# Weight and bias products of two group-normed attention layers placed elsewhere, and the order of the first loads

**Profile.** The page is one execution under the profiler, slowest core; times in us unless marked ns, Lnnn a source line. Parts: engine busy times, 40 slices in busy tenths (PEclk is TensorE's granted clock), DMA queues, the critical chain, the costliest instruction groups (busy, mean ns, idle before and its releaser), DMA issues.

```text
span 376.0 us, 4607 instructions; the slowest of 8 cores (367.7 to 376.0 us)
## 1 busy us (share of the span) xinstructions
PE 342.1 (91%) x1776; PEld 236.4 (63%) x1776; DVE 219.6 (58%) x361; ACT 168.3 (45%) x301; POOL 156.2 (42%) x92
## 2 busy tenths in 40 slices
PE   0699999999799999998889998789999999999994
PEld 0588877898688787886768866454445445433331
DVE  1634779652566687536696356749986786700114
ACT  1313366320252554314584223436446566578820
POOL 1010455500002556000595340844646577598930
PEclk9999999998879999999869999999999999999999
DMA  6910000000000000000000024548300000000011
GB/s 143 313 55 2 1 0 2 1 2 0 0 2 0 0 2 2 2 0 0 2 0 0 2 53 104 125 101 207 87 1 0 2 1 2 0 3 1 2 56 56
DMA packets 6726, 12.48 MB, mean 33 GB/s; under 512 B 1616, under 2 KB 1808, under 8 KB 6704
## 3 DMA queue, kind: packets, MB, share of 16 engines
q1 hardware_dynamic: 6224, 11.64, 11.6%
q0 software_dynamic: 192, 0.39, 0.4%
q10 hardware_dynamic: 288, 0.15, 0.2%
HBM read 4.80 MB, written 1.05 MB: 16 GB/s over the span
## 4 chain that ended last, share of the span: by engine, by line
PE 74%; DVE 19%; ACT 3%; DMA 2%; issue 1%; SPq 0%; POOL 0%; ACTq 0%; DVEq 0%
PE banks L365 31%; PE banks L640 8%; PE banks L651 8%; PE banks L612 5%; PE banks L487 5%; PE banks L658 4%; DVE half_max L1175 4%; DVE half_max L1163 4%; DVE row_max L1067 4%; PE banks L438 3%; DVE full_max L1070 2%; DMA xa<-in_x 2%; PE banks L678 2%; DVE turned L1078 2%; PE banks L381 1%; PE banks L441 1%
## 5 line engine op out<-in xcount | busy, mean ns | idle before, releaser
L1163 DVE TENSOR_REDUCE half_max<-banks 128x1 f32<-128x512 f32 x96 | 59.4, 681 | 19.8 <-PE banks L612 19.8
L365 PE MATMUL banks<-turned,v_hi 128*128 128x512 f32 x192 | 61.7, 403 | 0.0
L920 POOL TENSOR_TENSOR rden<-den,neg_one 128x1 f32<-128x1 f32 x24 | 13.0, 540 | 93.9 <-ACT probs L777 93.8
L640 PE MATMUL banks<-turned 97*128 97x512 f32 x128 | 48.3, 422 | 0.3 <-ACT h L878 0.3
L922 POOL TENSOR_TENSOR probs<-probs,rden 128x1024 f32<-128x1024 f32 x24 | 45.4, 1893 | 1.9
L612 PE MATMUL banks<-turned 96*128 96x512 f32 x96 | 39.7, 418 | 2.6 <-ACT probs3b L857 1.4
L640 PEld LDWEIGHTS banks<-turned 97*128 97x128 f32 x128 | 23.2, 189 | 27.9 <-issue 11.7
L365 PEld LDWEIGHTS banks<-turned,v_hi 128*128 128x128 f32 x192 | 35.9, 193 | 7.6 <-issue 0.7
L777 ACT ACTIVATE probs<-banks,bias 128x1024 f32<-128x1024 f32 x24 | 26.8, 1116 | 29.8 <-DVE bias L1071 25.4
L1078 DVE TENSOR_TENSOR turned<-banks,turned 128x512 fp32r<-128x512 f32 x48 | 31.0, 684 | 13.6 <-ACT turned L783 13.6
L365 PE MATMUL banks<-turned,v_lo 128*128 128x512 f32 x96 | 38.2, 398 | 0.0
(11 more groups left out here) (165 smaller groups left out, 636.1 us busy)
## 6 DMA issues: line engine op xcount, KB each, us to landing
raw<-in_w SPq DMA_DIRECT2D x4, 512.0 KB, 10.4
turned<-u_lo SPq DMA_DIRECT2D x24, 64.0 KB, 2.0
turned<-v_lo SPq DMA_DIRECT2D x12, 128.0 KB, 2.3
turned<-v_hi SPq DMA_DIRECT2D x12, 128.0 KB, 2.3
turned<-u_hi SPq DMA_DIRECT2D x18, 64.0 KB, 2.0
xa<-in_x SPq DMA_DIRECT2D x4, 256.0 KB, 5.2
out<-xa SPq DMA_DIRECT2D x4, 256.0 KB, 2.5
raw<-in_w SPq DMA_DIRECT2D x1, 768.0 KB, 12.0
```

What stands on the lines that cost most here:

```text
L365: ins = mm(dst, lhs[i], rhs[j], start=first and n == 0, stop=last and n == 2)
L640: mm(dst, stacks[g][1][0:ST + 1, jt // TCH, hd, tile(jt % TCH)], stacks[g][0][0:ST + 1, ch, hd, :], start=True, stop=True).then_inc(ring3_ ...
L1163: nc.vector.tensor_reduce(half_max[:, n % 2, m // NCH, m % NCH:m % NCH + 1], max_bank(c), AX_X, ALU.max).then_inc(max3_done, 1)
```

**Old kernel.**

| what | before |
|---|---|
| time, median of 3 (lowest, highest) | 377.1 us (375.84, 377.43) |
| profiled execution: its own time, span of its slowest core | 377.81 us, 376.0 us |
| TensorE busy (matmul) | 342.1 us, 91% |
| VectorE, ScalarE, GpSimd busy | 58%, 45%, 42% |
| TensorE busy in 96.00 to 102.40 us, granted clock | 3.76 us of 6.40, 0.92 |
| TensorE busy in 102.40 to 107.90 us, granted clock | 5.50 us of 5.50, 0.50 |

**Task.**

```python
h = group_norm(x, gn_w, gn_b)                 # 32 groups of 8 channels
q, k, v = (conv1x1(h, w, b) for w, b in ((wq, bq), (wk, bk), (wv, bv)))
attn = softmax(einsum('bic,bcj->bij', q2, k2) * C ** -0.5, axis=2)   # 1024 x 1024
out = conv1x1(einsum('bcj,bij->bci', v2, attn), wp, bp)
x = x + out
# then a third layer without a norm and a fourth with 8 heads
```

**Change tried.** The first transfer on SyncE's queue is now the q and k weights of layer 0, followed by channel tile 1 of the input as whole rows; channel tile 0 goes on ScalarE's queue, ahead of the constants. TensorE makes u of layer 0 before it waits for anything of the norm. The one bias function is cut in two: u_b and t_b are made after the group variance (layer 0), or ahead of the group mean (layer 1), and o_b, in layer 1 with out_b, before the second tile of the value weights. In layer 1 u is made after all weighted products of layer 0. The low half of u is taken on VectorE behind the first h (layer 0) or while GpSimd takes the power (layer 1). The norm's short chain loses one link, and the variance goes to another bank.

```diff
         VW_BANK = 4
+        BIAS_BANK, BIAS = 6, 8
...
         def _(sp):
-            for ch in range(NCH):
-                for t in range(CT):
-                    sp.dma_start(xa[:, t, chunk(ch)], x[:, t, chunk(ch)]).then_inc(x_loaded[ch], DMA)
             sp.dma_start(raw[:, 0, 0:2], w_gn[0][:, 0:2]).then_inc(wqk_loaded[0], DMA)
+            sp.dma_start(xa[:, 1, :], x[:, 1, :]).then_inc(x_loaded[1], DMA)
             sp.dma_start(raw[:, 0, 2:4], w_gn[0][:, 2:4]).then_inc(wvp_loaded[0], DMA)
...
                     pe.wait_ge(wvp_loaded[l], DMA)
+                else:
+                    make_o_bias(l)
                 for m in range(CT):
...
-            def make_biases(l):
+            def make_u_bias(l):
                 pe.wait_ge(bq_wide_set, l + 1)
-                pe.wait_ge(wvp_loaded[l], DMA)
-                dst = banks[:, 3, :]
+                if l:
+                    pe.wait_ge(x_new[l - 1], CT + 1)
                 for t in range(CT):
                     for m in range(CT):
-                        mm(dst[:, t:t + 1], raw[:, l, 1, m, tile(t)], col(l, "bq")[:, m:m + 1], start=m == 0, stop=m == CT - 1)
+                        mm(banks[:, BIAS_BANK, BIAS + t:BIAS + t + 1], raw[:, l, 1, m, tile(t)], col(l, "bq")[:, m:m + 1], start=m == 0, stop=m == CT - 1)
+                for m in range(CT):
+                    ins = mm(banks[:, BIAS_BANK, BIAS + CT:BIAS + CT + 1], bq_wide[:, l, m, :], col(l, "bk")[:, m:m + 1], start=m == 0, stop=m == CT - 1)
+                ins.then_inc(u_bias_made[l], 1)
+
+            def make_o_bias(l):
+
+                dst = banks[:, VW_BANK + 1, VW:]
                 for t in range(CT):
                     for m in range(CT):
-                        mm(dst[:, CT + t:CT + t + 1], raw[:, l, 3, m, tile(t)], col(l, "bv")[:, m:m + 1], start=m == 0, stop=m == CT - 1)
-                for m in range(CT):
-                    ins = mm(dst[:, 2 * CT:2 * CT + 1], bq_wide[:, l, m, :], col(l, "bk")[:, m:m + 1], start=m == 0, stop=m == CT - 1)
+                        mm(dst[:, t:t + 1], raw[:, l, 3, m, tile(t)], col(l, "bv")[:, m:m + 1], start=m == 0, stop=m == CT - 1)
                 if l == 1:
...
                         for g in range(NG):
-                            ins = mm(dst[:, 2 * CT + 1 + t:2 * CT + 2 + t], out_w[:, g, tile(t)], col(3, "b")[:, 2 * NG + g:2 * NG + g + 1],
-                                     start=g == 0, stop=g == NG - 1)
-                ins.then_inc(bias_made[l], 1)
+                            mm(dst[:, CT + t:CT + t + 1], out_w[:, g, tile(t)], col(3, "b")[:, 2 * NG + g:2 * NG + g + 1], start=g == 0, stop=g == NG - 1)
...
                 pe.wait_ge(gvar_in[l], 1)
-                mm(banks[:, 6, 2 * CT:3 * CT], gmean, vv[:, :], start=True, stop=True).then_inc(gvar_made[l], 1)
+                mm(banks[:, 7, 0:CT], gmean, vv[:, :], start=True, stop=True).then_inc(gvar_made[l], 1)
...
                         pe.wait_ge(exp_done[l - 1], NT)
-                if k == 3 and l < 2:
-                    pe.wait_ge(bias_done[l], 1)
                 if l < 2:
...
                     pe.wait_ge(x_new[l - 1], CT * NCH)
+                if j2 == 1 and l < 2:
+                    pe.wait_ge(u_bias_done[l], 1)
                 if j2 >= 2:
...
                 weigh(l, 0, 1, late)
-                if l == 0:
-                    make_u_weights(1)
-                    make_biases(1)
                 if l < 2:
...
+            make_u_weights(0)
             pe.wait_ge(consts_loaded, DMA)
...
             group_variance(0)
-            make_u_weights(0)
-            make_biases(0)
+            make_u_bias(0)
             attend(0)
+            make_u_weights(1)
+            make_u_bias(1)
+            group_mean(1)
             make_v_weights(1, 0)
-            group_mean(1)
             group_variance(1)
...
+            act.dma_start(xa[:, 0, :], x[:, 0, :]).then_inc(x_loaded[0], DMA)
             act.dma_start(ident_mean[:, :, :], consts).then_inc(consts_loaded, DMA)
...
                     if k == 0:
-                        act.wait_ge(bias_done[l], 1)
+                        act.wait_ge(u_bias_done[l], 1)
                     run(u_hi[:, which, chunk(ch)], banks[:, k, :], ACT.Identity, bias=u_b[:, l, which:which + 1]).then_inc(u_hi_done[l], 1)
...
+            split_u_weights(0)
             normalise(0, 0)
-            split_u_weights(0)
             normalise(0, 1)
             attend(0)
-            split_u_weights(1)
...
             run(v_w2[0].rearrange("p t c -> p (t c)"), gamma_wv, ACT.Copy).then_inc(w2_hi, 1)
+            split_u_weights(1)
             normalise(1, 0)
...
                 dve.wait_ge(gmean_made[l], 1)
+                tt(dm[:, :], mv[:, :, 0], banks[:, 6, 0:CT], ALU.subtract).then_inc(chain, 1)
                 nc.vector.tensor_copy(gm[:, :], banks[:, 6, 0:CT])
-                link(tt(dm[:, :], mv[:, :, 0], banks[:, 6, 0:CT], ALU.subtract))
+                links[0] += 1
+                dve.wait_ge(chain, links[0])
                 link(tt(dm[:, :], dm[:, :], dm[:, :], ALU.mult))
...
                 dve.wait_ge(gvar_made[l], 1)
-                ts(ve[:, :], banks[:, 6, 2 * CT:3 * CT], GN_EPS, None, ALU.add).then_inc(ve_made[l], 1)
+                ts(ve[:, :], banks[:, 7, 0:CT], GN_EPS, None, ALU.add).then_inc(ve_made[l], 1)
+                if l:
+                    split_u_weights(l)
                 dve.wait_ge(rstd_made[l], 1)
                 link(tt(gn_s[:, :], rstd[:, :], col(l, "gn_w"), ALU.mult))
-                link(tt(gn_t[:, :], gm[:, :], gn_s[:, :], ALU.mult))
-                tt(gn_t[:, :], col(l, "gn_b"), gn_t[:, :], ALU.subtract).then_inc(norm_made[l], 1)
+                for t in range(CT):
+                    ins = stt(out=gn_t[:, t:t + 1], in0=gm[:, t:t + 1], scalar=gn_s[:, t:t + 1], in1=col(l, "gn_b")[:, t:t + 1],
+                              op0=ALU.mult, op1=ALU.subtract, reverse1=True)
+                ins.then_inc(norm_made[l], 1)
                 dve.wait_ge(norm_made[l], 1)
...
                     ts(h[:, t, chunk(ch)], xa[:, t, chunk(ch)], gn_s[:, t:t + 1], gn_t[:, t:t + 1], ALU.mult, ALU.add).then_inc(h_made[l], 1)
+                if l == 0 and ch == 0:
+                    split_u_weights(0)
                 for t in range(CT):
...
                 dve.wait_ge(vw_hi_done[l], 1)
+                keep_o_bias(l)
                 tt(v_w[1][:, :, :], banks[:, VW_BANK:VW_BANK + CT, 0:VW], v_w[0][:, :, :].bitcast(F32), ALU.subtract).then_inc(vw_lo_done[l], 1)
-            def keep_biases(l):
-                dve.wait_ge(bias_made[l], 1)
-                nc.vector.tensor_copy(u_b[:, l, :], banks[:, 3, 0:CT])
-                tt(o_b[:, l, :], banks[:, 3, CT:2 * CT], col(l, "bp"), ALU.add)
+            def keep_u_bias(l):
+                dve.wait_ge(u_bias_made[l], 1)
+                nc.vector.tensor_copy(u_b[:, l, :], banks[:, BIAS_BANK, BIAS:BIAS + CT])
+                nc.vector.tensor_copy(t_b[:, l:l + 1], banks[:, BIAS_BANK, BIAS + CT:BIAS + CT + 1]).then_inc(u_bias_done[l], 1)
+
+            def keep_o_bias(l):
+                src = banks[:, VW_BANK + 1, VW:]
+                tt(o_b[:, l, :], src[:, 0:CT], col(l, "bp"), ALU.add)
                 if l == 1:
-                    tt(out_b[:, :], banks[:, 3, 2 * CT + 1:3 * CT + 1], col(3, "b_out"), ALU.add)
-                nc.vector.tensor_copy(t_b[:, l:l + 1], banks[:, 3, 2 * CT:2 * CT + 1]).then_inc(bias_done[l], 1)
+                    tt(out_b[:, :], src[:, CT:2 * CT], col(3, "b_out"), ALU.add)
...
-            for ch in range(NCH):
-                dve.wait_ge(x_loaded[ch], DMA * CT)
-                statistics(ch)
+            for t in range(CT):
+                dve.wait_ge(x_loaded[t], DMA)
+                for ch in range(NCH):
+                    statistics(ch, [t])
             dve.wait_ge(small_loaded, DMA)
...
             split_normalised(0, 0)
-            split_u_weights(0)
-            keep_biases(0)
+            keep_u_bias(0)
             split_normalised(0, 1)
...
             statistics(0)
-            split_u_weights(1)
-            keep_biases(1)
             ts(o_b[:, 2, :], col(2, "bv"), col(2, "gamma"), None, ALU.mult).then_inc(ob2_done, 1)
...
             split_normalised(1, 0)
+            keep_u_bias(1)
             split_normalised(1, 1)
...
```

More of the change, by code:

```diff
@@ L165, in build @@
         max_rows = [w.rearrange("p t c -> p (t c)")[0:PAIRS, 0:P] for w in u_w]
-        consts_loaded, small_loaded, x_loaded = sem("consts_loaded"), sem("small_loaded"), sems("x_loaded", NCH)
+        consts_loaded, small_loaded, x_loaded = sem("consts_loaded"), sem("small_loaded"), sems("x_loaded", CT)
         wqk_loaded, wvp_loaded, w2_loaded, w3_loaded, out_w_loaded = sems("wqk_loaded", 2), sems("wvp_loaded", 2), sem("w2_loaded"), sem("w3_loaded"), sem("out_w_loaded")
         ones_set, set_for_pool, bq_wide_set = sem("ones_set"), sem("set_for_pool"), sem("bq_wide_set")
```

(4 more changed lines are left out.)

**Outcome.** New time over old: 0.9871, so faster.

The changed kernel takes 372.49 us (median of four executions, three of them between 372.07 and 372.63) against 377.26 us before: a ratio of 0.9871, with a 95% interval of 0.984 to 0.9902, so 4.8 us less. The prediction was 371.6 us.

What follows compares the result with a forecast made beforehand. TensorE was taken to bound both places, with VectorE setting layer 0's start after the change. Savings of 2.3 us in layer 0, 2.6 in layer 1 and perhaps 0.6 more sum to 5.5: 371.6 us, between 367.8 and 375.8.

Steps and rivals of the forecast that it cites:

- Layer 0, 2.3 us: First layer: weight product runs while the input loads, first convolution starts about 3.9 us earlier; net 2.3 us saved.
- the bias products that come back: First layer: eight output-bias products return among the value weights, costing about 1.6 of the 4.06 us.
- the 0.4 us for the loads: First layer's start: weights travel ahead of half the input, for which 0.4 us was added.
- strongest way to a slower kernel: Input lands 4 us later and small products prolong the half clock after the second gap: about 378.5 us; slower 0.06.
- Layer 1, 4.7 us moved, about 2.1 paid back in the gap: Second layer: products leave the stretch before the last 48 weighted products, gap absorbs about 2.6 us; net about 2.6 saved.
- perhaps 0.6 more: Second layer: fewer one-column products ahead of the weighted products, perhaps 0.6 us saved beyond the net 2.6.

**Why the forecast time was right, and which step behind it was wrong.**

The time was right, 372.49 us against a forecast of 371.6, but by luck: its two terms were wrong by 2.6 us each, in opposite directions. The forecast gave 2.3 us to layer 0 and 3.2 to layer 1. Layer 0 gave none (0.3 us lost on the slowest core). Layer 1 gave 5.8: so much less the slowest core took from the first product that makes the values v of layer 0 to the same product of layer 1 (73.0 us and not 78.8). With layer 1's moves alone, layer 0 as it had been but for a norm chain shorter by one link, the kernel took 373.24 us, a ratio of 0.9865 (with an interval of 0.0045 to either side) against 0.9871 for all of it. The cause of the gain is layer 1: 4.74 us of weight and bias products left the stretch in front of layer 0's last 48 weighted products (values times softmax weights), where they stood on the path, for the waits of the second norm, where part of them is free; and those 48, no longer behind products of one column, run at the full clock.

**Layer 0, 2.3 us: wrong.** The step was: the input lands 0.4 us later than the 10.03 us of the kernel before, so the first convolution can start 3.9 us earlier, of which 1.6 go to the bias products that come back. The products left the path as said, and the chain behind the norm (h, the low half of u, the convolution) was the one that was summed: from the norm's first aggregate to the layer 0 values the mean of the eight cores went from 18.6 to 16.9 us. The step that failed is the 0.4 us for the loads. By that step the aggregate, 1.4 us behind the input before, would run at 11.85 us on the slowest core, 0.4 later than before; it ran at 15.04, 3.6 later, and on the mean core 3.2 later (13.4 and not 10.2). On the slowest core the second input tile came at 12.29, behind 512 KB of weights, and the small vectors, queued behind the other tile, 1.46 us after the statistics were done. The forecast named a late input (4 us) as its strongest way to a slower kernel, but gave it little weight; the small vectors it didn't name. More executions say the same: with the new layer 0 the last core reached its values at 32.3 us, and at 31.7 and 32.4 in two variants that differ only further on; with the old one at 31.8, and at 32.4 with layer 1's moves alone.

Two runs show that the load order moves the wait and doesn't remove it. With the input tile ahead of the weights the statistics began by 8.8 us at the latest, but the group mean then stood behind the late weight product, and the kernel took 371.75 us, not apart from the change by its interval. With the small vectors ahead of the input the input came last, and it took 376.55. What the early weight product is worth shows with the new loads but that product behind the variance again: 372.94 us, level with the change.

The Trainium skill, "DMA: Bandwidth & Descriptors", section "Issuing engines are not separate DMA queues", says that transfers started by different engines run on the same 16 DMA engines and interleave, so that starting them on several saves only the time of starting. By that, two queues would change the order of arrival and add no bandwidth. The runs agree as far as they go: each order tried made a different load the late one, on the slowest cores the small vectors (15.0 us), the weights (10.9 us, with the input first) or the input (16.3 us, with the small vectors first).

Part of the forecast's saving was also not there to be had on every core. Before the change four of the eight cores began the first convolution at the full clock (0.48 us for the first product, not 0.77), behind the string of weight and bias products; after it all eight began at the half clock (0.79 to 0.80). From that first product to the layer 0 values the mean core took 9.7 us before and 11.5 after, about the 1.6 us that the forecast gave to the returning bias products; but these take only 0.79 of it on the slowest core. The mean core reached its layer 0 values 1.5 us later than before, and only the last core, which sets the time, was level.

**Layer 1, 4.7 us moved, about 2.1 paid back in the gap: right.** The gap between the weighted products and the first convolution grew from 5.91 to 8.38 us on the slowest cores, by 2.5, so that 2.27 of the 4.74 us that had left stayed saved, where the forecast had 2.6. The group mean did queue behind the products that had come, and in the gap every piece of the path is now TensorE's.

**Layer 1, "perhaps 0.6 more" because fewer one-column products stand in front of the weighted products: right in kind, too small by far.** Before the change TensorE came from 28 instructions of one column and ran the next 5 us at a granted clock of 0.66, a mean of its half and full levels (1.2 and 2.4 GHz); the 48 weighted products took 12.62 us. Now they take 10.87 at 1.00: 1.75 us. To show that this is the one-column products' doing, 28 such instructions were put back in that place, with nobody reading their results: they took 3.02 us, and the 48 behind them 12.68. A string of 256-column products of the same 3.02 us, in 14 instructions, left the 48 at 10.90. The rest is behind the gap. There the convolutions up to the first values took 8.42 us before and 6.63 after, 1.8 less, because the clock now falls earlier, among the value weights at the end of the gap, and has risen again soon after 100.55, in the middle of the first convolution. No run changed this part by itself; but with the 28 instructions put back the half clock began earlier in the gap (its bias products took 2.98 us and not 1.78), and gap and convolutions together took 16.7 us and not 15.0. The sum is 4.74 + 1.75 - 2.47 + 1.79 = 5.8 us between the layers' value products on these cores; 0.3 of it is lost in layer 0 and another 0.3 behind layer 1, so that 5.2 show in the span (376.0 to 370.8).

The Trainium skill, "TensorE: Matmul & The Clock Gate", Part 1, section "What's actually happening", says that the low clock is the default and activity releases it, with two levels only. The traces agree on the levels: the same four products cost 1.92 us and 0.91. The matmul-busy column of the profile did not foretell the fall here: it reads fully busy through the string of 28 one-column instructions (3.02 of 3.02 us, at a granted clock of 1.00), after which the clock is low.

The clock also sets what is uncertain. From the end of layer 0's weighted products to the first values of layer 1 the cores of the changed kernel took 14.8 to 14.9 us (six cores) or 16.5 (two), and with layer 1's moves alone two took 18.1: the same instructions, with the half clock beginning earlier or ending later.

**What to carry to other kernels.**

Before a load is put ahead of another, look up what each of them gates, the smallest too: here each new order of loads only chose which one came last, and the product that it freed showed nothing in the time. One-column products are priced with what runs behind them: here 3.0 us of them cost another 1.8 in the 48 products that followed, and 3.4 up to the next layer's values. And where all cores run the same program, compare a stage on all of them; the slowest core before and after were different ones, and the mean of the early stage moved the other way.

**What the runs showed of the hardware that was not expected.**

A string of 28 matmul instructions of one column, through which TensorE was busy without a break at the full clock, was followed by a granted clock of 0.66 over 5 us; 14 instructions of 256 columns in the same 3.02 us were followed by 1.00. Whether the columns or the number of instructions make the difference stays open.

Putting 146 KB ahead of a 512 KB input transfer on one queue made its statistics start at 12.0 to 16.4 us, where it was 7.2 to 11.1: about 6 us later on the mean core for 0.9 us later in issue. Which part of that is the small pieces of those loads and which the other queue's head start stays open.
